# The FFN projection of a fused attention layer: its PSUM target moved from psA to psB

## What was changed

The tiles of f accumulate in psB instead of psA. TensorE waits once per chunk for psB's release before the four tiles, and each Silu that reads a tile becomes a release of psB, for whatever next writes psB. The waits per bank of psA are skipped for these tiles. All other projections stay as they were.

```diff
-            def proj_tile(m, to, evac_fn, rhs_buf, rhs_deps):
+            def proj_tile(m, to, evac_fn, rhs_buf, rhs_deps, ps=None):
+                ps_t = psA if ps is None else ps
...
-                r0 = psA_bank_rel[bk]
-                if r0 is not None:
-                    wait("tensor", r0[0], r0[1])
+                if ps is None:
+                    r0 = psA_bank_rel[bk]
+                    if r0 is not None:
+                        wait("tensor", r0[0], r0[1])
...
-                    op("tensor", lambda e, k=k, ti=ti, bk=bk, rb=rhs_buf: e.matmul(
-                        psA[:, bk * 512:(bk + 1) * 512],
...
+                    op("tensor", lambda e, k=k, ti=ti, bk=bk, rb=rhs_buf, pt=ps_t:
+                       e.matmul(
+                           pt[:, bk * 512:(bk + 1) * 512],
...
             def evac_f(to, bk, pe_n):
                 wait("scalar", s_pe, pe_n)
                 op("scalar", lambda e, to=to, bk=bk: e.activation(
-                    xnT[:, to * T:(to + 1) * T], psA[:, bk * 512:(bk + 1) * 512],
+                    xnT[:, to * T:(to + 1) * T], psB[:, bk * 512:(bk + 1) * 512],
                     AF.Silu), [(s_ac, 1)])
-                psA_bank_rel[bk] = (s_ac, s_ac.n)
+                add_rel("psB", (s_ac, s_ac.n))
...
                 set_rel("a_m", (s_pe, pe_io))
+                wait_rel("tensor", "psB")
+                set_rel("psB")
                 for to in range(4 * j, 4 * j + 4):
                     proj_tile("f", to, evac_f, xn2T,
-                              [(s_ac, ac_ln_done)])
+                              [(s_ac, ac_ln_done)], ps=psB)
```

More of the change, by code:

```diff
@@ L490, in proj_tile @@
                         incs = [(s_pe, 1)]
-                    op("tensor", lambda e, k=k, ti=ti, bk=bk, rb=rhs_buf: e.matmul(
-                        psA[:, bk * 512:(bk + 1) * 512],
-                        wring[k % NRING][:, (ti % 8) * 128:(ti % 8 + 1) * 128],
-                        rb[:, ti * T:(ti + 1) * T],
-                        start=(ti == 0), stop=(ti == NT - 1)), incs)
+                    op("tensor", lambda e, k=k, ti=ti, bk=bk, rb=rhs_buf, pt=ps_t:
+                       e.matmul(
+                           pt[:, bk * 512:(bk + 1) * 512],
+                           wring[k % NRING][:, (ti % 8) * 128:(ti % 8 + 1) * 128],
+                           rb[:, ti * T:(ti + 1) * T],
+                           start=(ti == 0), stop=(ti == NT - 1)), incs)
                 pending_wfree[0] += 1
```

## The program it belongs to

```python
xn = layernorm(x)
q, k, v = xn @ Wq + bq, xn @ Wk + bk, xn @ Wv + bv      # 16 heads of 128
qf, kf = elu(q) + 1, elu(k) + 1                         # in chunks of 128 rows
inter = qf @ (sum of kf^T v over the earlier chunks)
A     = causal(qf @ kf^T)                               # inside the chunk
s = ((inter + A @ v) / (z_inter + z_intra + 1e-6)) @ Wo + bo
W3 = clip(round(W / mean(|W|)), -1, 1)                  # ternary FFN weight
g = silu((layernorm(xn) * lnw + lnb) @ W3)
y = x + s * g
```

## Baseline

| | |
|---|---|
| times of two runs | 4136.77 and 4385.95 us |
| profiled execution, time | 4169.32 us |
| its span, slowest core | 4167.8 us |
| spans of all cores | 4095.0 to 4167.8 us |
| mean granted TensorE clock, slowest core | 0.819 |
| PE busy | 2927.5 us (70%) |
| DVE busy | 1136.7 us (27%) |
| ACT busy | 1095.7 us (26%) |
| share of the chain that ended last: PE, DMA, DVE, issue, ACT | 60%, 13%, 9%, 8%, 8% |

### Profiler output for the unedited kernel

The page is one execution under the profiler, slowest core; times in us unless marked ns, Lnnn a source line. Parts: engine busy times, 40 slices in busy tenths (PEclk is TensorE's granted clock), DMA queues, the critical chain, the costliest instruction groups (busy, mean ns, idle before and its releaser), DMA issues.

```text
span 4167.8 us, 43402 instructions; the slowest of 8 cores (4095.0 to 4167.8 us)
## 1 busy us (share of the span) xinstructions
PE 2927.5 (70%) x15876; PEld 1481.5 (36%) x15876; DVE 1136.7 (27%) x1469; ACT 1095.7 (26%) x1248; POOL 219.5 (5%) x268
## 2 busy tenths in 40 slices
PE   1344546668967597659867796759765986869776
PEld 1111113334433344334433443334433444334433
DVE  4222452322122321331232312232123221232121
ACT  2000102332233132413232323313242323312221
POOL 2232021000000000000000000000000000000000
PEclk7676768888988798879978897879887988768877
DMA  6898876144423552254314541355225541344213
GB/s 206 264 300 287 269 240 192 60 153 159 135 61 101 174 152 78 67 178 150 112 48 144 167 146 53 98 170 152 81 74 180 136 112 59 106 129 128 82 62 118
DMA packets 225228, 581.82 MB, mean 140 GB/s; under 512 B 26240, under 2 KB 26336, under 8 KB 200448
## 3 DMA queue, kind: packets, MB, share of 16 engines
q1 hardware_dynamic: 198144, 436.30, 34.6%
q0 software_dynamic: 26880, 142.74, 10.0%
HBM read 503.43 MB, written 75.50 MB: 139 GB/s over the span
## 4 chain that ended last, share of the span: by engine, by line
PE 60%; DMA 13%; DVE 9%; issue 8%; ACT 8%; POOL 1%; DVEq 0%; ACTq 0%; SPq 0%; POOLq 0%
PE psA L491 53%; DMA wsc<-pcast 6%; DVE xn2T L455 3%; DMA y<-xres 3%; DMA wring<-wsc 2%; DVE kvbf L671 2%; ACT scr L644 2%; ACT scr L649 1%; DMA xres<-x 1%; PE psB L431 1%; ACT vtok L580 1%; PE psB L618 1%; PE psB L437 1%; PE psB L624 1%; POOL wsc L239 1%
## 5 line engine op out<-in xcount | busy, mean ns | idle before, releaser
L491 PE MATMUL psA<-xnT,wring 128*128 128x512 bf16 x6144 | 1472.6, 406 | 382.7 <-DMA wring<-wsc 342.9
L491 PEld LDWEIGHTS psA<-xnT,wring 128*128 128x128 bf16 x6144 | 629.7, 103 | 1222.7 <-issue 654.4
L491 PE MATMUL psA<-xn2T,wring 128*128 128x512 bf16 x2048 | 521.8, 422 | 244.5 <-DVE ksumst L685 244.5
L491 PE MATMUL psA<-qat,wring 128*128 128x512 bf16 x2048 | 474.6, 397 | 59.8 <-ACT scr L719 59.8
L491 PEld LDWEIGHTS psA<-xn2T,wring 128*128 128x128 bf16 x2048 | 215.4, 106 | 541.5 <-issue 365.1
L491 PEld LDWEIGHTS psA<-qat,wring 128*128 128x128 bf16 x2048 | 207.0, 101 | 326.1 <-issue 135.0
L598 DVE TENSOR_TENSOR a_m<-psA,maskb_s 128x1024 bf16<-128x1024 f32 x32 | 39.2, 1225 | 847.6 <-PE psA L590 847.6
L510 ACT ACTIVATE scr<-psA,bs_q 128x512 f32<-128x512 f32 x128 | 87.9, 687 | 676.6 <-PE psA L491 676.6
L431 PE MATMUL psB<-identb_s,xns 128*128 128x128 bf16 x512 | 59.7, 309 | 225.2 <-DVE xn2T L455 134.8
L539 ACT ACTIVATE vg<-psA,bs_v 128x512 bf16<-128x512 f32 x128 | 87.9, 687 | 468.5 <-PE psA L491 468.5
L519 DVE SCALAR_TENSOR_TENSOR qat<-scr 128x512 bf16<-128x512 f32 x128 | 88.6, 692 | 434.2 <-ACT scr L513 434.2
(11 more groups left out here) (98 smaller groups left out, 2427.9 us busy)
## 6 DMA issues: line engine op xcount, KB each, us to landing
wring<-wsc SPq DMA_DIRECT2D x1280, 256.0 KB, 2.8
wsc<-pcast POOLq DMA_DIRECT2D x160, 256.0 KB, 8.3
xln<-x POOLq DMA_DIRECT2D x32, 1024.0 KB, 9.2
xres<-w_f SPq DMA_DIRECT2D x32, 1024.0 KB, 7.1
xres<-x POOLq DMA_DIRECT2D x32, 1024.0 KB, 7.6
y<-xres POOLq DMA_DIRECT2D x32, 1024.0 KB, 6.8
xres<-w_q SPq DMA_DIRECT2D x16, 1024.0 KB, 6.2
xres<-w_k SPq DMA_DIRECT2D x16, 1024.0 KB, 8.2
```

The source lines that it names most:

```text
L491: op("tensor", lambda e, k=k, ti=ti, bk=bk, rb=rhs_buf: e.matmul(psA[:, bk * 512:(bk + 1) * 512], wring[k % NRING][:, (ti % 8) * 128:(ti % ...
```

## On the chip

The edit saved 3.7% of the run time.

| | before | after |
|---|---|---|
| median, lowest of all timed runs | 4147.73, 4135.5 us (10 runs) | 3999.61, 3989.41 us (12 runs) |
| ratio to before | 1 | 0.9632, 95% interval 0.9594 to 0.9669 |
| profiled execution: spans of the eight cores | 4095.0 to 4167.8 us | 3955.1 to 3991.7 us |
| mean granted clock, all cores | 0.817 to 0.832 | 0.841 to 0.849 |

The change made the kernel faster by 3.7%, some 153 us of 4148. In some runs of both kernels one die ran at a lower clock and the time was some per cent longer; the ratio leaves these out.

What follows compares the result with a forecast made beforehand. Where the change acts, TensorE was taken as bound by a wait on VectorE. From 4153 us, 146 us saved less 27 us of new waits, net 119 us, gave 4030 us, range 3960 to 4115.

Steps and rivals of the forecast that it cites:

- The adds leave the path: Before each chunk's first FFN matmul: two state adds and two small ones, 4.56 us, leave TensorE's wait, 146 us over 32 chunks.
- The adds hide behind the FFN matmuls: In each chunk, the 4.56 us of VectorE adds run beside FFN matmuls lasting 15.78 us, long enough to hide them.
- The next chunk's transposes of k, which write psB, wait for the last Silu that reads it: At the next chunk's start, transposes begin 1.14 us later, on the path, in three of four chunks per superchunk: 27 us lost.
- The clock of the FFN matmuls: At the FFN matmuls' start, idle of 3.5 us instead of 8 may keep the high clock: up to 2 us more per chunk.
- The counter-case: In the FFN matmuls, low clock lasts 4.56 us longer: 73 us of gain lost, about 4107 us; within 2% had chance 0.22.

## Afterwards

### Why the prediction was right, and which term was missing

The main cause is the wait on VectorE that left TensorE's path. Before, the first FFN matmul of each chunk waited until VectorE had read psA for two state adds; now it waits only for the VectorE product that reads psB ahead of those adds, and the adds run beside the FFN matmuls. On core 5 the idle time before these matmuls fell from 243.5 to 101.7 us. With the wait on both adds put back into the changed kernel, and the target still in psB, the gain was gone: 1.0008 times the kernel before (0.9991 to 1.0024), against 0.9632 without it. With the wait on the first add alone put back the ratio was 0.9866.

**The adds leave the path, 4.56 us in each of 32 chunks, 146 us: right.** In the mean of cores 1 to 5 the idle stretch shrank from 244.6 to 98.9 us, by 145.7. It is the wait and not the move that counts: with psA kept as target and one add less on the path, the kernel took 0.9851 times as long.

**The adds hide behind the FFN matmuls: right.** They take 2.28 us each, as before, and the FFN matmuls 515.8 us in all against 516.0. Reading psA on VectorE while TensorE writes psB slowed neither here. The Trainium skill ("PSUM — Partial Sum Buffer", Summary: rules for kernel authors) advises a different bank when PSUM is read while a matmul runs; the traces of this case agree, with 2.28 us for the add beside the matmuls and alone.

**The next chunk's transposes of k, which write psB, wait for the last Silu that reads it, 27 us lost: right as a wait, wrong as a loss.** The wait is there: the time from the end of the FFN matmuls to the transposes grew by 29.2 us in all, mean of cores 1 to 5. This is the step that failed: the sum took idle time for lost time. The inter and intra matmuls of the attention (qf with the state, A with v), which follow the transposes, ran faster by 23.4 us and the denominators behind them by 5.6 us, 29.0 together; the mean granted clock in the former rose from 0.646 to 0.890. With the Silu wait taken out of the changed kernel the clock there fell to 0.585 and the time did not fall: 0.9646 (0.9609 to 0.9684) against 0.9619 (0.9578 to 0.966) on the same chip. So the net was near the gross: some 153 us by the ratio (137 to 168 by its interval), where 146 - 27 = 119 were forecast. In the profiled executions the spans of cores 1 to 5 fell by 143.7 us in the mean. With the 27 us left out, the forecast's sum, which started from 4153 us, would have come to 4153 - 146 = 4007 us, near the measured 4000, but by luck: nothing in the forecast foresaw that the clock would give back what the wait took.

**The clock of the FFN matmuls, up to 2 us a chunk more: did not come.** The forecast held that an idle stretch of 3.5 us in place of 8 might leave TensorE at 2.4 GHz. In the chunk read it was 2.75 us, and the clock was 0.50 (1.2 GHz) in it, in the first 4.8 us of FFN matmuls (12 started), and already in the KV matmuls ahead of it (those that form kf^T v), behind another idle stretch of 3.49 us. So there the shorter stretch had no high level to keep, and in no chunk of cores 1 to 5 did one last: the first microsecond of the FFN matmuls was at 0.50 in all of them. The mean clock in the FFN matmuls is 0.865 in both kernels, and the KV matmuls took 6.2 us more in all, 50.3 against 44.1.

**The counter-case, half of the gain lost to a longer low stretch: did not come.** It would have shown as FFN matmuls that take some 73 us longer, and they took 0.2 us less.

What stays open is how 1.05 us of idle time before the transposes keeps the clock up in matmuls that start 5.3 us later. The engine was idle for about 2.4 us just before these with and without the wait, and some chunks came out the other way: with the Silu wait and the wait on one add, the fourth chunk of a superchunk had 0.591 there, and in the kernel before the third had 0.844. The Trainium skill ("TensorE: Matmul & The Clock Gate", What's actually happening) says that the gate watches how busy TensorE has been, and that this watch runs freely and does not restart when a kernel starts; a shift of the work against that watch would fit, but no run here shows it.

### What to carry to other kernels

When an engine waits for a buffer that another engine still reads, look for a second buffer that comes free earlier, and count the wait from the earlier release to the later one: here 4.56 us a chunk, and the count held to a microsecond in 146. Count the new release that the second buffer needs as well, but don't book idle time of TensorE as lost until the granted clock in the stages behind it has been compared. Six kernels, with two, one or no adds waited for and with or without the other wait, were enough here to tell what sets the time from what goes with the clock.

### What the hardware showed that was not expected

With a short pause of TensorE, later matmuls were faster, and about as much was won as the pause cost (29.0 and 29.2 us in all, by the stages). With a 1.05 us wait ahead of the transposes the inter and intra matmuls had a mean granted clock of 0.876, 0.795 and 0.890 in three kernels; without it 0.646, 0.618 and 0.585, in each case with the same 2.4 us idle stretch directly before them. In the chunk read before the change, the clock was 1.00 in the 2.9 us of transposes and scores ahead of that stretch and 1.00 in the stretch, and 0.53 in the 3.4 us of matmuls behind it. So it went in 99 of the 160 chunks of cores 1 to 5 of that kernel: over 0.99 ahead, under 0.6 behind, with 2.35 to 2.55 us of idle time between.
